# A transformer block on one core: the order of the turns in odd units, fewer waits, and left-over parts one unit sooner

## The diff under test

In odd units TensorE's turns of the layer norm and of the divided result move ahead of the turn of the result; before, the order was result, back, layer norm. Of TensorE's waits, many are dropped or made conditional. GpSimd makes the left-over parts of a layer norm group in the even unit ahead of the turn, behind the masking of the keys and ahead of the attention's parts; in units 2 and 3 the attention's parts stand ahead of the weight additions.

```diff
@@ -404,22 +404,25 @@
             for u in range(0, LAST_UNIT + 1):
                 if u in (0, 2, 4):
                     rstd(3 + u // 2)
-                G = turn_group(u)
-                if G is not None:
-                    if G == 3:
-                        pool.wait_ge(bl_in, 16)
-                    left_parts(G)
+                if u == 1:
+                    pool.wait_ge(bl_in, 16)
+                    left_parts(3)
                 if k_group(u) is not None:
                     mask_keys(k_group(u))
+                if u >= 2 and turn_group(u + 1) is not None:
+
+                    left_parts(turn_group(u + 1))
+                if u == B - 2:
+                    left_parts(GROUPS + 2)
+                if 2 <= u < 4 and is_batch(u):
+                    alt_parts(u)
                 if u < 4:
                     weight_adds(4 + u)
-                if u == B - 2:
-                    left_parts(GROUPS + 2)
                 if is_batch(u - 2):
                     residual(u - 2)
                 if u in (8, 10, 12):
                     rstd2((u - 8) // 2)
-                if is_batch(u) and u < B - 1:
+                if (u < 2 or u >= 4) and u < B - 1:
                     alt_parts(u)
 
             def residual2(g, p):
@@ -998,26 +1001,24 @@
             value_rows(0)
 
             for u in range(0, LAST_UNIT + 1):
+
+
+
                 if is_batch(u + 2):
                     b = u + 2
-                    if u < 2:
-                        pe.wait_ge(km1_ready, 1)
-                    else:
-                        pe.wait_ge(km_ready, b // GB - 1)
-                    pe.wait_ge(both_copied, b // GB)
-                    if b // GB == 1:
-                        pe.wait_ge(fourth_keys, 2)
-                    else:
-                        pe.wait_ge(fourth_in, 5 * 16 * (b // GB - 1))
-                    pe.wait_ge(q_copied, b // GB)
-                    pe.wait_ge(max_ready, 3 * b)
-                    if k_group(u - 1) is not None:
-                        pe.wait_ge(k_copied, k_group(u - 1) - 1)
+                    if b % GB == 0:
+                        pe.wait_ge(q_copied, b // GB)
+                        if b // GB == 1:
+                            pe.wait_ge(km1_ready, 1)
+                            pe.wait_ge(both_copied, 1)
+                            pe.wait_ge(fourth_keys, 2)
+                        else:
+                            pe.wait_ge(km_ready, b // GB - 1)
+                            pe.wait_ge(fourth_in, 5 * 16 * (b // GB - 1))
+                    elif k_group(u - 1) is not None:
                         pe.wait_ge(both_copied, k_group(u - 1))
-                    if is_batch(u - 1):
+                    if q_group(u - 1) is None and k_group(u - 1) is None and is_batch(u - 1):
                         pe.wait_ge(ot_copied, u)
-                    if is_batch(u - 3):
-                        pe.wait_ge(pr_ready, u - 2)
                     if u == 1:
                         pe.wait_ge(gates_copied, 1)
                     if u == 2:
@@ -1036,37 +1037,36 @@
                     hidden(0, 0)
                 if is_batch(u + 1):
                     b = u + 1
-                    pe.wait_ge(qa_ready, b + 1)
-                    pe.wait_ge(ex_ready, 2 * b)
+                    if u >= B - 2:
+                        pe.wait_ge(qa_ready, b + 1)
+                    if u < 2:
+                        pe.wait_ge(ex_ready, 2 * b)
                     pe.wait_ge(v_copied, b)
                     if is_batch(u - 2):
                         pe.wait_ge(att_copied, 2 * (u - 1))
                     if turn_group(u - 1) is not None:
                         pe.wait_ge(ht_ready, GB * (turn_group(u - 1) + 1))
                         pe.wait_ge(hl_ready, turn_group(u - 1))
-                    if is_batch(u - 1):
-                        pe.wait_ge(at_ready, u)
                     scores_k(b)
                 if is_batch(u):
                     if u == 0:
                         pe.wait_ge(set_by_dve, 5 + VRING)
-                    pe.wait_ge(ex_ready, 2 * (u + 1))
-                    pe.wait_ge(v_copied, u + 1)
+                    if u == B - 1:
+                        pe.wait_ge(ex_ready, 2 * (u + 1))
+                        pe.wait_ge(v_copied, u + 1)
                     after_maxima(u, 1)
                     values(u)
                 if k_group(u) is not None:
                     g = k_group(u)
-                    pe.wait_ge(ht_ready, GB * (g + 1))
-                    pe.wait_ge(hl_ready, g)
+                    if u == 0:
+                        pe.wait_ge(ht_ready, GB * (g + 1))
+                        pe.wait_ge(hl_ready, g)
                     after_maxima(u, 2)
-                    pe.wait_ge(q_copied, g - 1)
                     chunk(g, C_K, bank(5)[:, 0:GT], k_done)
                     chunk(g, C_B, bank(5)[:, GT:2 * GT], b_done)
                 if q_group(u) is not None:
                     g = q_group(u)
                     after_maxima(u, 2)
-                    pe.wait_ge(k_copied, g - 1)
-                    pe.wait_ge(both_copied, g)
                     chunk(g, C_Q, bank(5)[:, 0:GT], q_done)
                 if u == 0:
                     after_maxima(u, 3)
@@ -1081,33 +1081,35 @@
                     if u == 2:
                         pe.wait_ge(wp_in, 16)
                         pe.wait_ge(wl_ready, 3)
-                    pe.wait_ge(att_copied, 2 * (u - 1))
+                    if u > B - 2:
+                        pe.wait_ge(att_copied, 2 * (u - 1))
+                        pe.wait_ge(pr_ready, u - 2)
+
+                def turned_back():
+                    pe.wait_ge(alt_ready, 2 * u)
+                    after_exponents(u, 1)
+                    if u > B - 2:
+                        pe.wait_ge(att_copied, 2 * (u - 1))
+                    turn_back(u - 1)
+
+                if is_batch(u - 2):
                     after_maxima(u, 3)
-                    if u >= 3:
-                        pe.wait_ge(pr_ready, u - 2)
                     project(u - 2)
                 if is_batch(u + 2):
-                    pe.wait_ge(max_ready, 3 * (u + 3))
+                    after_maxima(u, 3)
                     turn_maxima(u + 2)
+                if turn_group(u) is not None:
+
+                    after_exponents(u, 2)
+                    turn(turn_group(u), bank(1)[:, 0:GT], bank(2)[0:LROWS, GT:GT + GT // 2].bitcast(BF16))
+                    if is_batch(u - 1):
+                        turned_back()
                 if is_batch(u) and u < B - 1:
                     pe.wait_ge(ot_copied, u + 1)
-                    after_exponents(u, 2)
                     turn_result(u, bank(3))
-                if is_batch(u - 1):
-                    pe.wait_ge(at_ready, u)
-                    pe.wait_ge(alt_ready, 2 * u)
-                    after_exponents(u, 1)
-                    if u >= 2:
-                        pe.wait_ge(att_copied, 2 * (u - 1))
-                    turn_back(u - 1)
-                if turn_group(u) is not None:
-                    G = turn_group(u)
-                    after_exponents(u, 1)
-                    pe.wait_ge(hl_ready, G - 1)
-                    after_exponents(u, 2)
-                    turn(G, bank(1)[:, 0:GT], bank(2)[0:LROWS, GT:GT + GT // 2].bitcast(BF16))
+                if turn_group(u) is None and is_batch(u - 1):
+                    turned_back()
                 if is_batch(u + 1):
-                    after_exponents(u, 2)
                     value_rows(u + 1)
                 if u == B - 2:
                     hidden(0, 1)
```

## The program it belongs to

```python
ada = silu(cond) @ w_ada + b_ada
shift_a, scale_a, gate_a, shift_f, scale_f, gate_f = split(ada, 6, axis=-1)
h = ln(x) * (1 + scale_a[:, None, :]) + shift_a[:, None, :]
q, k, v = split_heads(h @ w_qkv + b_qkv)          # 16 heads x 9
a = softmax(q @ k.T * 9 ** -0.5) @ v
x = x + gate_a[:, None, :] * (merge_heads(a) @ w_proj + b_proj)
h = ln(x) * (1 + scale_f[:, None, :]) + shift_f[:, None, :]
h = gelu(h @ w_fc1 + b_fc1) @ w_fc2 + b_fc2
out = x + gate_f[:, None, :] * h
```

## Where the time went without the edit

| | |
|---|---|
| median of 3 runs | 161.66 us (161.49 to 161.81) |
| profiled execution: time, span | 161.24 us, 159.2 us |
| TensorE matmul, weight load busy | 147.6 us (93%), 116.6 us (73%) |
| VectorE, ScalarE, GpSimd busy | 98.0 us (62%), 91.3 us (57%), 82.7 us (52%) |
| chain that ended last | TensorE 71%, GpSimd 9%, VectorE 9%, ScalarE 5%, issue 3% |

### One profiled run, no edit

One profiled execution on the slowest core, in us unless ns is written; L12 is line 12 of the kernel. 1 busy time (PEld: TensorE's weight loads), 2 busy tenths in 40 slices (PEclk: granted clock), 3 DMA queues, 4 the chain that ended last, 5 costly groups with the idle time before them and its releaser, 6 DMA issues.

```text
span 159.2 us, 5102 instructions
## 1 busy us (share of the span) xinstructions
PE 147.6 (93%) x1941; PEld 116.6 (73%) x1941; DVE 98.0 (62%) x288; ACT 91.3 (57%) x213; POOL 82.7 (52%) x236
## 2 busy tenths in 40 slices
PE   7987899999979999999999998898999999999992
PEld 2665665888758778777777776675789788889882
DVE  6598996888777758778878778732524325321003
ACT  3177948587769477458448546558634623642340
POOL 7117732806856970951962953673475774662110
PEclk9999999999999999999999999999999999999998
DMA  3891620109230147100100100000001011101111
GB/s 74 240 266 40 187 88 4 26 25 244 69 82 7 27 121 178 29 5 0 32 0 4 30 0 4 2 4 0 4 0 37 7 32 43 37 0 37 41 37 37
DMA packets 11833, 8.37 MB, mean 53 GB/s; under 512 B 1097, under 2 KB 11138, under 8 KB 11810
## 3 DMA queue, kind: packets, MB, share of 16 engines
q1 hardware_dynamic: 11810, 8.05, 18.7%
HBM read 6.23 MB, written 1.20 MB: 47 GB/s over the span
## 4 chain that ended last, share of the span: by engine, by line
PE 71%; POOL 9%; DVE 9%; ACT 5%; issue 3%; POOLq 0%; ACTq 0%; DVEq 0%
PE upper L1177 12%; PE upper L884 8%; PE lower L875 7%; PE lower L935 6%; PE upper L865 5%; PE upper L856 5%; PE upper L935 5%; PE upper L825 3%; PE lower L912 2%; PE upper L891 2%; DVE nm L696 2%; PE lower L901 2%; POOL km L364 2%; PE lower L936 2%; PE lower L848 1%
## 5 line engine op out<-in xcount | busy, mean ns | idle before, releaser
L491 ACT ACTIVATE ex<-lower 128x1024 f32<-128x1024 f32 x32 | 31.0, 1021 | 24.1 <-PE lower L875 24.1
L696 DVE TENSOR_REDUCE nm<-upper 128x4 f32<-128x512 f32 x32 | 20.6, 685 | 8.8 <-PE upper L868 8.8
L1177 PE MATMUL upper<-w,hg 128*128 128x144 f32 (+2 forms) x160 | 21.3, 286 | 0.4 <-ACT hg L592 0.4
L1177 PEld LDWEIGHTS upper<-w,hg 128*128 128x128 f32 (+2 forms) x160 | 20.2, 189 | 1.2 <-ACT hg L592 0.6
L592 ACT ACTIVATE hg<-lower 128x256 f32<-128x256 f32 (+1 forms) x23 | 8.8, 384 | 20.0 <-PE lower L936 19.8
L702 DVE TENSOR_REDUCE nm<-upper 128x8 f32<-128x1024 f32 x16 | 19.4, 1215 | 0.0
L884 PE MATMUL upper<-ex,vp 128*32 128x128 f32 x512 | 17.3, 275 | 0.3 <-DVE nm L696 0.3
L364 POOL TENSOR_TENSOR km<-kt,few 128x768 f32<-128x768 f32 x6 | 8.8, 1471 | 16.4 <-ACT kt L513 16.4
L865 PE MATMUL upper<-km,qt 32*128 32x384 f32 x128 | 14.8, 531 | 1.3 <-issue 1.0
L884 PEld LDWEIGHTS upper<-ex,vp 128*32 128x32 f32 x512 | 13.1, 109 | 2.5 <-issue 0.8
L480 ACT ACTIVATE ht<-lower,mod 128x128 f32<-128x128 f32 x32 | 12.9, 454 | 3.4 <-PE lower L851 2.8
(11 more groups left out here) (159 smaller groups left out, 333.5 us busy)
## 6 DMA issues: line engine op xcount, KB each, us to landing
gates<-gate_d SPq DMA_DIRECT2D x1, 1152.0 KB, 8.0
out_x<-yo SPq DMA_DIRECT2D x7, 144.0 KB, 1.9
gates<-gate_d SPq DMA_DIRECT2D x1, 864.0 KB, 6.2
xs<-in_x SPq DMA_DIRECT2D x4, 144.0 KB, 2.9
xs<-in_x SPq DMA_DIRECT2D x2, 288.0 KB, 5.7
bl<-left_d SPq DMA_DIRECT2D x1, 512.0 KB, 4.8
qt<-kt SPq DMA_DIRECT2D x6, 64.0 KB
k<-kt SPq DMA_DIRECT2D x24, 9.0 KB
```

Source lines behind the costliest of these rows:

```text
L491: nc.scalar.activation(ex[:, b % 2, 2 * i:2 * i + 2, :], lower[:, 2 * i:2 * i + 2, :], ACT.Exp, scale=SCALE).then_inc(ex_ready, 1)
L696: nc.vector.tensor_reduce(nm[:, r, TILE * j + MROW:TILE * j + MROW + 4], bank(4 + j).rearrange("p (h m) -> p h m", h=4), AX.X, ALU.max, ne ...
L1177: mm = nc.tensor.matmul(bank(6 + b)[:, 0:D], hg[0:n, g % 2, c, b * N:(b + 1) * N], w2[0:n, c, :], start=(c == 0), stop=(c == NCH - 1))
```

## On the chip

The kernel now needs 1.2% less time.

The kernel takes 159.67 us (median of 4 runs, 159.34 to 160.08) against 161.70 us before (161.49 to 161.81): a ratio of 0.9881, 95% interval 0.9857 to 0.9905. It is faster by about 2.0 us. The profiled execution took 160.08 us, its span 157.9 us. The units do not start at the same time in all traces, though nothing ahead of unit 0 was changed: unit 0's first scores start at 21.4 to 22.6 us in the eight profiled executions of this study, one of each kernel (21.51 us before, 21.99 us after). So beside the medians the text uses the stretch from unit 1's first scores to unit 13's in each trace, which leaves that out.

What follows compares the result with a forecast made beforehand. TensorE was taken as busy almost throughout 14 units of about 5.8 us, VectorE nearly as full. Terms 1.3 + 0.9 + 0.6 - 0.4 - 0.6 = 1.8 us off 161.66 gave 159.9 us, between 158.0 and 161.8.

Steps and rivals of the forecast that it cites:

- Dropped waits: Ahead of the first score matmuls: about half of up to nine semaphore waits go, 0.1 us per unit, 1.3 us gained.
- Unit 3: Turn of the left-over parts, delayed by GpSimd's weight addition: parts made a unit sooner remove TensorE's wait, 0.9 us gained.
- The layer norm's turn between maxima and result: Result's turn waits for ScalarE's copy; layer norm turn put in between saves about 0.15 us in four odd units, 0.6 us.
- VectorE's later division: Result's turn comes 0.7 us later, so VectorE's division and copies do too, with 0.55 us idle before maxima: 0.4 us lost.
- Units 9 and 11: GpSimd's work in units 8 and 10 only permuted, attention's parts later, two more turns behind them: 0.3 us lost twice, 0.6 us.
- The rival: Gaps without releaser are VectorE waits; later division delays maxima 0.4 us in seven odd units: 162.6 us; chance of slower 0.18.

## Looking back

### Why the prediction was right

The forecast was 159.9 us, faster, and 159.67 us was measured. The main cause is the dropped waits, which other waits of the kernel imply: TensorE's list is 133 instructions shorter, and part of that time lay on the path. With the waits dropped and nothing else the kernel took 160.82 us against 161.55 us (ratio 0.9958, interval 0.9936 to 0.9980); with everything of the change but the dropped waits it took 161.30 us (ratio 0.9983, 0.9963 to 1.0003). The two add up to 1.0 us and the whole gives 2.0 us. In the traces, from unit 1 to unit 13, they give 0.75 and 0.13 us, and together 1.50 us. Nearly all of the surplus lies in the even units 4, 6, 8 and 10 (0.59 us): as long as all waits stand, the new order makes them longer, and the dropped waits take most of that away; 0.13 us lies in unit 3. Taken one after the other, GpSimd's new list gives 0.06 us of the 1.50, the new order of the turns 0.07 us and the dropped waits 1.37 us. The terms of the sum:

- Dropped waits, forecast 1.3 us at 0.1 us per unit. Alone they gave 0.73 us, and they are not worth the same everywhere. The even units 4, 6, 8 and 10 became 0.98 us shorter together; units 3, 9 and 11 became 0.68 us longer, since TensorE came sooner to a turn for which GpSimd's left-over parts were not ready. Together with the sooner parts the full price comes through: the stretch from unit 1 to unit 13 takes 69.83 us with the new order and parts alone, and 68.46 us with the waits dropped as well, 1.37 us. The forecast counted up to nine waits ahead of the first scores; ahead of those of odd units there are ten, and there the price lies (0.16 to 0.32 us each), while ahead of those of even units eight cost nothing that can be seen.
- Unit 3, forecast 0.9 us by parts made ahead of the weight additions. With GpSimd's new list alone it became 1.01 us shorter, from 6.61 to 5.60 us. In the whole change it was 0.74 us, because TensorE then waits 0.52 us for VectorE at the start of unit 4. Right.
- The layer norm's turn between maxima and result, forecast 0.6 us in four odd units. Put on top of GpSimd's new list, the order takes 0.48 us off units 5 and 7 and 0.51 us off units 9 and 11, 0.99 us: the mechanism was right, and the term too small.
- VectorE's later division, taken back at 0.4 us. On top of GpSimd's new list, and with all waits, the order makes the four even units 0.67 us longer (23.19 to 23.86 us). With the waits dropped as well they took 22.29 us, against 22.08 us with the waits dropped and the old order: 0.21 us of the loss is left. VectorE's idle time ahead of the maxima fell from 0.55 to 0.36 us in unit 8, but the maxima start 1.17 us behind the first scores as before; what comes too late is VectorE's copy of the left-over parts, which ends just when TensorE comes to wait for it. That VectorE's work comes later was right; that the loss grows with the waits around it had not been seen.
- Units 9 and 11, taken back at 0.6 us. They became 0.90 us longer. The reading that GpSimd's work of units 8 and 10 is only permuted, so that the attention's parts end where the left-over parts had ended, was right: in unit 9 they end 5.19 us behind the first scores with GpSimd's new list alone, where the left-over parts had ended at 5.21 us. That alone costs 0.91 us, more than the 0.6 us, since the turn that needs these parts comes 4.6 us behind the first scores and the layer norm's turn and the value rows still stand behind it. The new order of the turns takes 0.51 us of it back. The dropped waits add 0.50 us, because they bring TensorE to unit 9 sooner and GpSimd not; the wait there is then 0.83 us. With GpSimd's reciprocal root moved behind the attention's parts the two units took 10.74 us instead of 12.66, and the kernel 158.08 us.
- The end behind unit 13 became 0.38 us shorter, which the sum did not have.

So the sum came out within 0.2 us by luck in part, from terms that were off in both directions: too much for the waits by themselves, nothing for the two halves helping each other, too little for the order in odd units, too little for what it costs in the even ones and for units 9 and 11. The rival was that the gaps without a releaser are waits for VectorE, whose later division would delay every maximum, to 162.6 us (0.4 us in each of seven units on top of the forecast). The delay did not come, and for the first scores the rival falls: with the dropped waits put back ahead of them alone, the gaps without a releaser there went from 1.8 us (with 1.1 us more that stood under ScalarE's name) back to 4.0 us of weight load idle time, and the even units became 0.93 us longer together. But in part it was right. Of the nine gaps without a releaser at the projection, 3.2 us together, seven were waits for VectorE's maxima in the kernel before already; and 0.74 us of the 1.8 us that are left at the first scores is the wait for VectorE in unit 4. What stays open is why the units start up to 1.1 us apart in different traces, and whether the kernel or the execution decides that; that start is part of every median above.

### What to carry to other kernels

A wait that another wait already implies is not free on an engine that is full: look for idle time with no releaser ahead of an instruction with many waits, and count the waits. First see whether another engine's work ends just ahead of the end of that idle time: then it is a wait for that engine, whatever the view calls it. Where a second engine works without a pause up to the point where the first one needs it, as GpSimd does here from the end of unit 8 on (73.56 to 79.39 us, about 5.8 us with the old list and the new), a gain on the first engine only makes it arrive sooner at the other's result; so price the two edits together, and order the second engine's list by what is needed first. An operation needed only later, like the reciprocal root (made at 77.56 us, read by VectorE at 83.80 us), belongs behind one needed next.

### What the runs showed of the hardware

The traces hold TensorE's wait instructions too, though no view of the profile lists them: 250 before, 117 after, each with one or two waits (416 before, 160 after). 228 of the 250 last 51 ns, and where several follow on each other without holding TensorE up, the next starts 0.105 to 0.111 us behind the one before it, in 25 of 38 cases before. At the start of unit 9, where the first thing that TensorE waits for is a copy of ScalarE's (`qt`, L515 before and L518 after), they stand so, in us:

| | copy ends | wait instructions start | the first scores' weight load |
|---|---|---|---|
| before | 75.28 | 75.32, 75.42, 75.53, 75.63 | 75.71 |
| whole change, waits of first scores back | 74.44 | 74.48, 74.58, 74.69, 74.80 | 74.87 |
| whole change | 73.74 | 73.87 | 73.95 |

Behind the first, which waits for the copy, three more are paid one by one. In the whole change the one that is left waits for VectorE, whose addition ends at 73.83 us. With ten waits instead of two ahead of the first scores of units 5, 7, 9 and 11, the even units before them took 0.16 to 0.32 us longer, with no other edit than waits ahead of first scores.

Eight instead of four ahead of those of unit 8 cost nothing that can be seen: from unit 7's value rows to unit 8's first scores it was 0.46 us before (69.54 to 70.00) and 0.46 us with the dropped waits alone (68.86 to 69.32). The four wait instructions there start at 69.21, 69.31, 69.42 and 69.52 us, in between the weight loads of the turns and the value rows, and the scores' weight load comes at 70.00 us. So wait instructions passed while earlier work still goes on are hidden, and those behind a wait that holds TensorE up are paid: 133 of them at 0.106 us would be 14 us, by an estimate, and the change won 1.4 us by them. Ahead of the scores for the exponents in unit 8 three wait instructions instead of two (three waits more) made it 0.11 us more from the end of VectorE's copy to the weight load (0.13 to 0.24 us).

The busy times show none of this; the views call the gaps issue, or show nothing. The Trainium skill, page Perfetto Trace Analysis, section on the per-instruction lifecycle, says that for an instruction of the sequencer alone the profiler's window holds the execution and not the semaphore wait. These traces agree in part: of the wait instructions before, 228 last 51 ns, but 21 of the other 22 have a second condition and end 0.04 to 0.05 us behind the event that it names, so that the wait for the second stands in the window. One ahead of the projection of unit 9 starts at 78.22 us and lasts 1.12 us, until VectorE's maxima end at 79.30 us.
